# First attention: values leave undivided and are scaled in the token part; two context transpositions move

## The edit

The spreading transposition, the copy of its result and the multiplication leave the first attention. ACT copies the undivided values of a quad from PSUM instead. DVE takes one reciprocal of 16 sums a batch, and SP stores them to a new DRAM tensor of 16 x 3,200. In the token part the reciprocals are loaded spread over 32 partitions a head (16 loads more a group), and POOL multiplies them into the loaded rows before ACT and DVE split those into high and low parts. The context transpositions 1 and 2 move behind score 1 and behind the values of quad 3, and banks change with them.

```diff
     PLAN = (...
-            ("p0", 0, 1), ("q0", 0, 0), ("f1", 2, 1), ("f2", 2, 0), ("p1", 0, 1), ("q1", 0, 3),
-            ("w3", -1, 2), ("k2", 1, 3), ("p2", 0, 1), ("q2", 0, 0), ("p3", 0, 1), ("q3", 0, 2),
+            ("p0", 0, 1), ("q0", 0, 0), ("f1", 2, 1), ("p1", 0, 3), ("q1", 0, 0), ("w3", -1, 2),
+            ("f2", 2, 1), ("k2", 1, 3), ("p2", 0, 1), ("q2", 0, 0), ("p3", 0, 1), ("q3", 0, 2),
...
 # SP, store(b)
+                sp.wait_ge(inv_ready, b.n + 1)
+                sp.dma_start(keep.inv_dram[:, bass.ds(b.n * N, N)].rearrange("h n -> n h"), inv[:, b.par],
+                             allow_slow_non_contiguous=True).then_inc(stored[b.par], 16)
...
 # PE, values(b, q)
-                pe.wait_ge(inv_ready, 2 * quad + 2)
-                nc.tensor.transpose(spread_of(q), rexp[:, q % 2].rearrange("n j d -> n (j d)"), keep.ident[0:N, 0:N]).then_inc(av_done, 1)
+                last.then_inc(av_done, 1)
...
 # PE, batch(b)
                 turn(b, 0)
+
+                score(b, 1)
                 fill(far, 1)
-
-                score(b, 1)
-                fill(far, 2)
                 turn(b, 1)
                 values(prev, 3)
+                fill(far, 2)
                 keys(nxt, 2)
                 turn(b, 2)
...
 # ACT: spread(b, q) becomes
+            def values_out(b, q):
...
+                nc.scalar.activation(at[:, b.par, q, :], sums_of(q), ACT.Copy).then_inc(at_ready, 1)
...
 # DVE: four inverse(b, q) and four scale(b, q) a batch become one
+            def inverse(b):
...
+                nc.vector.reciprocal(inv[:, b.par], sums[:, b.par]).then_inc(inv_ready, 1)
...
 # token part, SP, load_at(g, k)
+                for h in range(P // DH):
+                    sp.dma_start(rb[DH * h:DH * (h + 1), k, :],
+                                 keep.inv_dram[P // DH * k + h, bass.ds(g * TOK, TOK)].partition_broadcast(DH)).then_inc(at_loaded, 16)
...
 # token part, ACT, attn_hi(g, k)
-                act.wait_ge(at_loaded, (g + 1) * 16 * DC)
-                wait(act, t_stored, (g - 1) * 32)
+                act.wait_ge(at_scaled, g * DC + k + 1)
...
 # token part, POOL
+            def scale_rows(g):
+
+                wait_alone(pool, at_loaded, (g + 1) * 16 * DC * (1 + P // DH), passed)
+                for k in range(DC):
+                    nc.gpsimd.tensor_tensor(at_in[:, k, :], at_in[:, k, :], rb[:, k, :], ALU.mult).then_inc(at_scaled, 1)
```

More of the change, by code:

```diff
@@ L541, in attention_phase @@
         nmax, sums = s.sb("a_nmax", [N, 2, HEADS]), s.sb("a_sums", [N, 2, HEADS])
-        inv, rexp = s.sb("a_inv", [N, 2, 4]), s.sb("a_rexp", [N, 2, 4, DH])
-        rb = s.sb("a_rb", [P, 2, N])
+        inv = s.sb("a_inv", [N, 2, HEADS])
         at = s.sb("a_at", [P, 2, QUADS, N])
@@ L557, in sums_of @@
             return landing(f"w{q}")[:, 0:N]
-        def spread_of(q):
-            return landing(f"w{q}")[:, P:P + N]
         def scores(buf):
@@ L571, in attention_phase @@
         keep.keys_all, keep.values_all, keep.scores_all, keep.at_all = B * NK, B * MT, B * PAIRS, B * QUADS
-        keep.last_at = at[:, (B - 1) % 2]
+        keep.last_at, keep.last_inv = at[:, (B - 1) % 2], inv[:, (B - 1) % 2]
         v_act, v_dve = s.sem("a_v_act"), s.sem("a_v_dve")
@@ L575, in attention_phase @@
         p_turned, pT_ready = s.sem("a_p_turned"), s.sems("a_pT_ready", 2)
-        inv_ready, av_done = s.sem("a_inv_ready"), s.sem("a_av_done")
-        rb_ready, at_ready = s.sem("a_rb_ready"), keep.at_ready
+        inv_ready, av_done = keep.inv_ready, s.sem("a_av_done")
+        at_ready = keep.at_ready
         block = keep.block
@@ L756, in values @@
                         h = 4 * q + j
-                        nc.tensor.matmul(av[DH * j:DH * (j + 1), :], vn[b.par][0:rows_of(t), t, DH * h:DH * (h + 1)],
-                                         pT[0:rows_of(t), q % 2, j, t, :], start=t == 0, stop=t == MT - 1)
-                pe.wait_ge(inv_ready, 2 * quad + 2)
-                nc.tensor.transpose(spread_of(q), rexp[:, q % 2].rearrange("n j d -> n (j d)"), keep.ident[0:N, 0:N]).then_inc(av_done, 1)
+                        last = nc.tensor.matmul(av[DH * j:DH * (j + 1), :], vn[b.par][0:rows_of(t), t, DH * h:DH * (h + 1)],
+                                                pT[0:rows_of(t), q % 2, j, t, :], start=t == 0, stop=t == MT - 1)
+                last.then_inc(av_done, 1)
             def batch(b):
@@ L877, in queries_hi @@
                 nc.scalar.activation(qn[b.par][:, :, HI], qn[b.par][:, :, LO].bitcast(F32), ACT.Copy).then_inc(q_hi, 1)
-            def spread(b, q):
+            def values_out(b, q):
                 if not there(b):
                     return
[L882 to L885, removed]
+                act.wait_ge(av_done, b.n * QUADS + q + 1)
+                if q == 0:
+                    wait(act, stored[b.par], b.pair * 32)
+                nc.scalar.activation(at[:, b.par, q, :], sums_of(q), ACT.Copy).then_inc(at_ready, 1)
             def batch(b):
                 prev, nxt, far = b.prev(), b.next(), moved(b, 2)
-                spread(prev, 2)
+                values_out(prev, 2)
                 fill_hi(nxt, 5)
@@ L900, in batch @@
                 fill_hi(far, 1)
-                fill_hi(far, 2)
                 turned(b, 1)
                 exp(b, 2)
-                spread(prev, 3)
+                fill_hi(far, 2)
                 exp(b, 3)
+                values_out(prev, 3)
                 key_hi(nxt, 2)
@@ L920, in batch @@
                 value_out(nxt, 1)
-                spread(b, 0)
+                values_out(b, 0)
                 turned(b, 6)
@@ L928, in batch @@
                 value_out(nxt, 3)
-                spread(b, 1)
+                values_out(b, 1)
                 turned(b, 8)
@@ L997, in turned @@
                                       turned_half(h, 0)[:, 0:AV].rearrange("p (t n) -> p t n", n=N)).then_inc(pT_ready[0], 1)
-            def inverse(b, q):
+            def inverse(b):
                 if not there(b):
                     return
[L1002 to L1007, removed]
+                dve.wait_ge(exp_done, (b.n + 1) * HEADS)
+                wait(dve, stored[b.par], b.pair * 32)
+                nc.vector.reciprocal(inv[:, b.par], sums[:, b.par]).then_inc(inv_ready, 1)
             def output_weights_lo():
@@ L1019, in queries_lo @@
                                         ALU.subtract).then_inc(q_lo, 1)
[L1021 to L1028, removed]
             def batch(b):
                 prev, nxt, far = b.prev(), b.next(), moved(b, 2)
-                scale(prev, 2)
                 row_max(b, 0)
@@ L1042, in batch @@
                 fill_lo(far, 0)
+                row_max(b, 2)
                 fill_lo(far, 1)
-                row_max(b, 2)
                 turned(b, 1)
@@ L1047, in batch @@
                 fill_lo(far, 2)
-                scale(prev, 3)
-                inverse(b, 0)
                 turned(b, 2)
@@ L1061, in batch @@
                 row_max(b, 7)
-                inverse(b, 1)
                 turned(b, 6)
-                scale(b, 0)
                 row_max(b, 8)
@@ L1071, in batch @@
                 value_out(nxt, 2)
-                scale(b, 1)
                 turned(b, 8)
@@ L1078, in batch @@
                 value_out(nxt, 4)
-                inverse(b, 2)
                 turned(b, 9)
@@ L1096, in batch @@
                 turned(b, 14)
-                inverse(b, 3)
+                inverse(b)
                 key_lo(nxt, 7)
@@ L1115, in tokens_phase @@
     GROUPS = d.B * d.N // TOK
-    HALF = TOK // 2
+    HALF, DH = TOK // 2, d.D // HEADS
     assert GROUPS * TOK == d.B * d.N and HALF <= BANK
@@ L1150, in tokens_phase @@
         b2_row, fold_rows = s.sb("t_b2_row", [P, D]), s.sb("t_fold_rows", [P, 3, D])
+        with ExitStack() as shared:
+            rb = Scope(nc, shared).sb("t_rb", [P, 2, DC, TOK])[:, LO]
         wide = s.sb("t_wide", [P, 2, DC, TOK], F32R)
@@ L1170, in tokens_phase @@
         ve_h_ready, ve_q_ready, rs_h_ready, rs_q_ready = (s.sem(f"t_{n}_ready") for n in ("ve_h", "ve_q", "rs_h", "rs_q"))
-        zg_ready, x1_ready = s.sem("t_zg_ready"), keep.tx1_ready
+        zg_ready, x1_ready, at_scaled = s.sem("t_zg_ready"), keep.tx1_ready, s.sem("t_at_scaled")
         zh_ready, zq_ready, c_ready, xb_ready, xo_ready, x1b_ready = (
@@ L1191, in attention_stored @@
                     batches = -(-TOK // d.N) if isinstance(g, int) and g == 0 else d.B
-                    sp.wait_ge(keep.attn_stored[par], 16 * ((batches + 1 - par) // 2))
+                    sp.wait_ge(keep.attn_stored[par], 32 * ((batches + 1 - par) // 2))
             def load_at(g, k):
@@ L1236, in group @@
                     if j == 5 and not last:
+                        wait(sp, t_stored, g * 32)
                         wait(sp, c_ready, g * TG)
@@ L1271, in _ @@
                          keep.last_at).then_inc(keep.attn_stored[(d.B - 1) % 2], 16)
+            sp.wait_ge(keep.inv_ready, d.B)
```

(7 more changed lines are left out.)

## The program it belongs to

```python
# x (32, 100, 512), ctx (32, 722, 384), 16 heads of 32, layer 0:
q = (x @ Wq + bq)      # per head
k = (ctx @ Wk + bk)
v = (ctx @ Wv + bv)
scores = einsum('bhqd,bhkd->bhqk', q * SCALE, k)
probs = softmax(scores, axis=-1)
attn = einsum('bhqk,bhkd->bhqd', probs, v)
out = attn.transpose(0, 2, 1, 3).reshape(B, Tx, D) @ Wo + bo
h = gelu(layernorm(out) * ln_g + ln_b @ W1 + b1)
x = x + out + h @ W2 + b2
# layer 1: one head, layernorms folded into its weights, on the same ctx
```

## Where the time went without the edit

| what | before |
|---|---|
| median of 3 runs | 2860.74 us (2859.79 to 2861.39) |
| profiled execution, its own time / its span | 2860.25 us / 2857.8 us |
| busy in the span: PE, DVE, ACT, POOL | 2759.7 (97%), 1706.3 (60%), 1595.8 (56%), 258.0 (9%) us |
| share of PE in the chain that ended last | 91% |
| DVE reciprocals, line 1005, x128 | 22.2 us, 173 ns each |
| DVE spreading of them, line 1007, x128 | 29.1 us, 227 ns each |
| DVE multiplication, line 1028, x128 | 33.3 us, 260 ns each |
| DVE low part of the rows in the token part, line 1449, 128x640, x20 | 19.5 us, 986 ns each |
| POOL addition in the token part, 128x512, line 1602, x25 | 36.1 us, 1477 ns each |

### Profiler output for the unedited kernel

One profiled execution on the slowest core, in us unless ns is written; L12 is line 12 of the kernel. 1 busy time (PEld: TensorE's weight loads), 2 busy tenths in 40 slices (PEclk: granted clock), 3 DMA queues, 4 the chain that ended last, 5 costly groups with the idle time before them and its releaser, 6 DMA issues.

```text
span 2857.8 us, 62681 instructions
## 1 busy us (share of the span) xinstructions
PE 2759.7 (97%) x24452; PEld 2381.4 (83%) x24452; DVE 1706.3 (60%) x3369; ACT 1595.8 (56%) x3438; POOL 258.0 (9%) x345
## 2 busy tenths in 40 slices
PE   8999999999999999999999988999999999799999
PEld 6978888888888888888888867989898989699998
DVE  4146666666666666666666665563636363666664
ACT  2346666666666666666666653433333433477775
POOL 0000000000000000000000000212222222222222
PEclk9999999999999999999999989999999999899999
DMA  6411111111111010101010123331312232655552
GB/s 216 159 51 47 29 46 29 45 31 37 38 28 48 26 50 26 50 26 50 26 50 26 34 60 91 90 91 52 88 53 78 64 73 72 164 156 157 159 159 63
DMA packets 220877, 202.72 MB, mean 71 GB/s; under 512 B 95697, under 2 KB 190289, under 8 KB 220626
## 3 DMA queue, kind: packets, MB, share of 16 engines
q1 hardware_dynamic: 220626, 199.13, 24.5%
HBM read 159.88 MB, written 39.21 MB: 70 GB/s over the span
## 4 chain that ended last, share of the span: by engine, by line
PE 91%; DVE 4%; issue 2%; ACT 1%; SPq 1%; DMA 1%; POOL 0%; POOLq 0%; DVEq 0%; ACTq 0%
PE a_ps L708 14%; PE a_ps L695 14%; PE a_ps L739 10%; PE t_ring L1318 10%; PE t_acc L1324 9%; PE a_ps L726 6%; PE a_ps L757 5%; PE b_sc L1890 4%; PE b_sc L1867 3%; PE a_ps L680 3%; PE t_ring L1299 2%; PE b_ff L1900 2%; PE b_tp L1855 2%; PE q_pq L424 2%; PE a_ps L760 1%
## 5 line engine op out<-in xcount | busy, mean ns | idle before, releaser
L988 DVE TENSOR_REDUCE a_nmax<-a_ps 100x1 f32<-100x722 f32 x512 | 459.8, 903 | 87.3 <-PE a_ps L726 82.5
L865 ACT ACTIVATE a_pr<-a_ps,a_nmax 100x722 f32<-100x722 f32 x512 | 440.4, 861 | 22.5 <-DVE a_nmax L988 17.4
L708 PE MATMUL a_ps<-wv_hl,a_cT 128*128 128x512 f32 (+1 forms) x1728 | 437.2, 400 | 0.0
L996 DVE COPY a_pT<-a_ps 128x300 f32<-128x300 f32 x512 | 239.5, 468 | 230.6 <-PE a_ps L739 227.4
L739 PE MATMUL a_ps<-ident,a_pr 100*128 100x100 f32 (+1 forms) x3072 | 362.0, 254 | 8.0 <-ACT a_pr L865 2.7
L708 PEld LDWEIGHTS a_ps<-wv_hl,a_cT 128*128 128x128 f32 (+1 forms) x1728 | 304.1, 182 | 71.5 <-issue 0.3
L739 PEld LDWEIGHTS a_ps<-ident,a_pr 100*128 100x128 f32 (+1 forms) x3072 | 290.8, 139 | 67.1 <-issue 55.0
L856 ACT ACTIVATE a_pT<-a_ps 128x300 f32<-128x300 f32 x512 | 216.0, 422 | 186.8 <-PE a_ps L739 184.7
L1318 PE MATMUL t_ring<-t_zT,t_w 128*128 128x320 f32 x1920 | 295.8, 309 | 0.1
L1318 PEld LDWEIGHTS t_ring<-t_zT,t_w 128*128 128x128 f32 x1920 | 289.1, 189 | 6.3 <-issue 0.5
L1324 PE MATMUL t_acc<-t_w,t_h_hl 128*128 128x512 f32 x1200 | 285.7, 390 | 0.0
(11 more groups left out here) (158 smaller groups left out, 3819.6 us busy)
## 6 DMA issues: line engine op xcount, KB each, us to landing
cn<-in_ctx_dram SPq DMA_DIRECT2D x48, 960.0 KB
t_w_raw<-in_L_xattn_W_dram SPq DMA_DIRECT2D x96, 256.0 KB, 2.8
b_cn<-in_ctx_dram SPq DMA_DIRECT2D x16, 960.0 KB
folded_queries<-t_wide SPq DMA_DIRECT2D x10, 960.0 KB, 5.2
b_tq<-folded_queries SPq DMA_DIRECT2D x64, 150.0 KB
xn<-in_x_dram SPq DMA_DIRECT2D x8, 800.0 KB
queries<-q_q SPq DMA_DIRECT2D x8, 800.0 KB, 4.5
a_qn<-queries SPq DMA_DIRECT2D x32, 200.0 KB, 5.5
```

Source lines behind the costliest of these rows:

```text
L708: last = nc.tensor.matmul(out[0:rows_of(t), :], cT[b.par][:, x, k, P * t:P * t + rows_of(t)], keep.wv_hl[:, y, k, :], start=(k, x, y) == ( ...
L865: nc.scalar.activation(pr[:, h % 4, :].rearrange("n (c m) -> n c m", c=2), scores(h % 2), ACT.Exp, bias=nmax[:, b.par, h:h + 1], accum_out ...
L988: nc.vector.tensor_reduce(nmax[:, b.par, h:h + 1], scores(h % 2), AX.XY, ALU.max, negate=True).then_inc(max_ready, 1)
L996: nc.vector.tensor_copy(pT[:, (h // 4) % 2, h % 4, 0:TB, :], turned_half(h, 0)[:, 0:AV].rearrange("p (t n) -> p t n", n=N)).then_inc(pT_re ...
```

## Expected

The prediction took PE to bound the first attention (busy 97% of the span, 91% of the chain of waits). Spreading transpositions (22 us) and moved transpositions (11 us) gave 33 us less, so 2828 us, 8 in 10 between 2808 and 2847.

## Timing with the edit

Run time went down by 1.0%.

The changed kernel took 2832.57 us (median of 4 runs, 2830.89 to 2834.50), the kernel before 2861.06 us on the same chip: a ratio of 0.990 with a 95% interval of 0.9886 to 0.9914, or 28.5 us less. The profiled execution took 2834.5 us, its span is 2832.7 us.

What follows compares the result with a forecast made beforehand.

Steps and rivals of the forecast that it cites:

- What counts is PE's own line: First attention: PE's own work and few waits set the time; DVE's 85 us of removed work are worth next to nothing.
- The spreading transpositions, 22 us: First attention, after a quad's value products: PE loses 128 spreading transpositions at 0.17 us each, 22 us.
- The upper bound of 0.24 us: Most that one spreading transposition costs PE, if the next matmul starts up to 0.16 us before the recorded end.
- the 0.15 us of issue idle of the weight loads: Idle before each spreading transposition, 19.6 us in all; may partly stay, as the next piece has its own wait.
- The moved transpositions, 11 us of the 16.4 us of waits: First attention: context transpositions' 16.4 us of waits for DVE's copy of turned probabilities; 11 us counted, turning 1 needing another bank.
- The sum: Whole kernel: 22 us for the spreading transpositions and 11 us for the moved ones, together 33 us.
- the first term: First attention: 22 us from PE's 128 lost spreading transpositions.
- The 26 us of waits: PE's waits for other engines from 200 to 1900 us, some 26 us, taken as small.
- Nothing for the token part: Token part: POOL's 20 multiplications at 1.85 us each fit in, stores of sums are off the path; nothing counted.
- The way to the other side: First attention: lost transpositions were hidden, turning 1 waits 0.75 us in 32 batches, 24 us more, 2885 us; slower: chance 0.07.

## Review

### Why the prediction was right, and where it was off

**What counts is PE's own line: right.** The forecast was that DVE's 85 us of lost work are worth next to nothing and PE's lost pieces and waits are worth 33 us. The main cause of the 28.5 us is that PE, which is busy in 97% of the span, lost work and idle gaps in each of the 32 batches of the first attention. Putting the 128 transpositions back on PE alone cost 16.9 us; putting DVE's operations back alone (89.8 us of busy time) cost nothing, 2832.30 against 2832.57 us.

**The spreading transpositions, 22 us: mechanism right, term too large.** The forecast set 0.17 us for each of 128, between bounds of 0.08 and 0.24 us. Undivided values alone, without the moved transpositions, made the kernel 17.5 us faster and a batch 0.46 us shorter, which is 0.12 us for each of four pieces, and putting a transposition back behind each quad of the changed kernel cost 16.9 us or 0.13 us each. The record of one says 306 ns. Two things made the term too large. The upper bound of 0.24 us let the next matmul start up to 0.16 us before the recorded end of the value products; in the changed kernel the turning (the transposition of one head's probabilities) starts 0.07 us before it, at 1012.83 us against 1012.90. So from the start of the value products to the start of the next piece only about 0.15 us went: 1.17 us instead of 1.31 to 1.41 us behind three quads of a batch, and instead of 1.26 us behind the fourth. And the 0.15 us of issue idle of the weight loads, of which the forecast said that it "may partly stay", moved to the next piece. Here are the weight loads of the turning behind a quad, first before, then after:

```profile
1028.61 0.55 PEld L739 LDWEIGHTS a_ps<-ident,a_pr 100*128 100x128 f32 x6
```

```profile
1012.83 0.52 PEld L738 LDWEIGHTS a_ps<-ident,a_pr 100*128 100x128 f32 x6 [0.15 <-issue]
```

Before, they began 0.09 us ahead of the turning's first matmul at 1028.70 us, while the spreading transposition ran; after, they begin with it, and the turning's record lasts 0.73 instead of 0.68 us. By such losses of the next pieces 0.15 us became 0.12 us.

The record of a matmul overlaps its neighbours: the 128 pieces have 39.5 us of busy time in the records, and taking them away brought 17.5 us. The Trainium skill, page Perfetto Trace Analysis, section Identifying the Most-Contended Engine, says that the busy share of matmuls is not a good measure of how close a kernel is to roofline, because pipelined instructions look smaller in the trace. No run here measures that distance; for the price of one piece busy time misled too, and there the records were larger than the worth.

**The moved transpositions, 11 us of the 16.4 us of waits: size about right, the account of it wrong.** Context transpositions 1 and 2 moved alone, in the kernel before, brought 10.4 us, and a batch became 0.45 us shorter, which is 14.4 us over 32. The forecast had one wait vanish and about a third of it come back. In the traces the recorded wait of 16.4 us vanished and one of 13.6 us came, turning 1 on the bank of context transposition 0, 0.47 us each in 29 batches. The gain came from gaps that the list of waits does not show. This is PE's timeline of a batch before, from turning 0 to the value products, with DVE's copy of context transposition 1:

```profile
1003.52 0.68 PE L739 MATMUL a_ps<-ident,a_pr 100*128 100x100 f32 x6
1004.76 0.55 PE L680 MATMUL a_ps<-ident,cn 128*128 128x128 f32 x3 [0.56 <-DVE a_pT L996]
1005.24 0.74 PE L726 MATMUL a_ps<-a_kt,a_qn 32*100 32x362 f32 x12
1005.87 0.56 DVE L965 TENSOR_TENSOR a_cT<-a_ps,a_cT 128x384 fp32r<-128x384 f32 x1 [0.20 <-ACT a_cT L834]
1005.91 0.55 PE L680 MATMUL a_ps<-ident,cn 128*128 128x128 f32 x3
1006.57 0.71 PE L739 MATMUL a_ps<-ident,a_pr 100*128 100x100 f32 x6
1007.21 1.24 PE L757 MATMUL a_ps<-a_pT,a_vn 128*32 128x100 f32 x48
```

and after, where the second context transposition stands behind the value products, with DVE's copy of context transposition 0:

```profile
988.38 0.68 PE L738 MATMUL a_ps<-ident,a_pr 100*128 100x100 f32 x6
988.99 0.74 PE L725 MATMUL a_ps<-a_kt,a_qn 32*100 32x362 f32 x12
989.67 0.55 PE L679 MATMUL a_ps<-ident,cn 128*128 128x128 f32 x3
989.99 0.55 DVE L963 TENSOR_TENSOR a_cT<-a_ps,a_cT 128x384 fp32r<-128x384 f32 x1
990.68 0.70 PE L738 MATMUL a_ps<-ident,a_pr 100*128 100x100 f32 x6 [0.47 <-DVE a_cT L963]
991.32 1.24 PE L756 MATMUL a_ps<-a_pT,a_vn 128*32 128x100 f32 x48
992.49 0.55 PE L679 MATMUL a_ps<-ident,cn 128*128 128x128 f32 x3
992.80 1.75 PE L694 MATMUL a_ps<-a_cT,wk_turned 128*128 128x362 f32 x9
```

A turning that nothing holds up hands over after 0.61 us (988.38 to 988.99) and a context transposition after 0.31 us (992.49 to 992.80). Before, the turning took 1.24 us to its successor, the first transposition 0.48 us, and the second 0.66 us: 0.63 + 0.17 + 0.35 = 1.15 us more than that. After, it is one gap, 989.67 to 990.68 us, 1.01 - 0.31 = 0.70 us. The difference is 0.45 us, what the moves alone took off a batch. The 0.35 us in front of turning 1 were a wait too: it wanted the bank of context transposition 1, which DVE had emptied only at 1006.43 us, 0.14 us ahead of its first matmul at 1006.57 us; the records put that gap down to issue. In the changed kernel the wait that the records do name has the same 0.14 us, from the end of DVE's copy at 990.54 us to 990.68 us. What the score's 0.17 us were is not shown. So three gaps became one.

**The sum: 33 us forecast, 28.5 us measured.** The shortfall is in the first term: 17.5 us for the undivided values instead of 22, against 10.4 us for the moves instead of 11. By the length of a batch the change took off 0.94 us, 30 us over 32. The whole time has about 2 us less. The parts ahead of and behind the first attention differ by a few us between the executions: from the start of the last output projection to the end of the span, where nothing was changed, the two profiled ones took 549.2 us before and 552.7 us after. The 26 us of waits that the forecast counted between 200 and 1900 us are those of the first attention (26.5 us); the same list has 12.2 us more in the token part, before and after.

**Nothing for the token part: right.** POOL's 20 multiplications of the reciprocals into the rows were put at 1.85 us each and out of the way; they took 1.68 us by the mean. The four of the first group ran from 1675.6 to 1681.7 us, inside the last batch, and the stretch of output projections kept its length, 588.7 against 588.6 us.

**The way to the other side: half of it came, and was paid for.** The strongest case against the change had turning 1 wait 0.75 us a batch for the low part of context transposition 0, and the lost transpositions worth nothing. That wait came, at 0.70 us with what the records call issue, but it replaced 1.15 us of other hold-ups instead of adding to them. And the lost transpositions were worth 17.5 us, not nothing.

### What to carry to other kernels

Where one engine is busy nearly all the time, price a removed piece by the step from the start of the piece ahead of it to the start of the piece behind it, with and without it, and not by its recorded duration: here 0.15 us and not 0.31 us, of which 0.12 to 0.13 us reached the time. Work taken from an engine that has slack is worth what the full engine waits for it, which here was nothing for 85 us. Before moving pieces around a wait, add up all excess gaps of the stretch against undisturbed hand-overs, as a short wait for a bank can stand in the records as issue.

### What the runs showed of the hardware

DVE's subtractions in the token part lasted much longer beside POOL's multiplications. The timeline of DVE and POOL in the changed kernel shows it:

```profile
1904.90 0.49 DVE L1503 TENSOR_TENSOR t_h_hl<-t_h,t_h_hl 128x320 fp32r<-128x320 f32 x1 [1.18 <-ACT t_h_hl L1399]
1905.46 0.69 DVE L1440 TENSOR_TENSOR t_w<-t_w_raw,t_w 128x512 fp32r<-128x512 f32 x1
1907.53 6.67 POOL L1582 TENSOR_TENSOR t_zn<-t_zn,t_rb 128x640 f32<-128x640 f32 x4 [29.29 <-DMA t_rb<-denominators]
1910.16 0.82 DVE L1503 TENSOR_TENSOR t_h_hl<-t_h,t_h_hl 128x320 fp32r<-128x320 f32 x1 [4.00 <-ACT t_h_hl L1399]
1911.83 0.93 DVE L1503 TENSOR_TENSOR t_h_hl<-t_h,t_h_hl 128x320 fp32r<-128x320 f32 x1 [0.86 <-ACT t_h_hl L1399]
1912.68 2.06 DVE L1440 TENSOR_TENSOR t_w<-t_w_raw,t_w 128x512 fp32r<-128x512 f32 x1
```

The same subtraction of 128x512 took 0.69 us ahead of POOL's multiplications and 2.06 us beside them, and the one of 128x320 took 0.82 and 0.93 instead of 0.49 us. The Trainium skill, page SBUF — State Buffer, section Who interferes with whom, says that a DVE instruction with two inputs in SBUF contends with a GpSimd instruction that reads SBUF. These rows agree; the contention was not isolated by a run. It did not come with the change: in the kernel before the same subtraction is as long beside POOL's additions.

```profile
1809.69 0.69 DVE L1453 TENSOR_TENSOR t_w<-t_w_raw,t_w 128x512 fp32r<-128x512 f32 x1
1812.15 7.24 POOL L1602 TENSOR_TENSOR t_xb<-t_xb,t_b_row 128x512 f32<-128x512 f32 x5 [71.33 <-DMA t_xb<-in_x_dram]
1818.17 1.78 DVE L1453 TENSOR_TENSOR t_w<-t_w_raw,t_w 128x512 fp32r<-128x512 f32 x1
```

Of the 80 subtractions of this line, the 14 that overlap a POOL instruction of more than 0.8 us took 1.71 us in the mean, and the other 66 at most 0.70 us; in the changed kernel it is 17 with 1.77 us and 63 with at most 0.70 us. In all, the change made these subtractions 4.0 us longer and those of 128x320 2.8 us. It cost nothing that mattered here: the only wait of PE for such a subtraction of weights in the whole trace is 0.6 us.
